# A convolution with routed experts: the front's work dealt out anew, and shared rows masked instead of blanked

### Which function is being tuned?

```python
# x [4, 512, 128], t [512, 128]
xf = rfft(layernorm(x), n=1024, axis=1); tf = rfft(t, n=1024, axis=0)
x = x + irfft(xf * tf[None], n=1024, axis=1)[:, :512]      # causal convolution along 512 rows
h = layernorm(x).reshape(2048, 128)
probs = softmax(h @ gate_w + gate_b)                        # 8 experts, the best one is used
y = probs[e] * (gelu(h @ w1[e] + b1[e]) @ w2[e] + b2[e])    # w1 128 -> 512, w2 512 -> 128
x = x + y
```

### What does the change do?

Loads: the second x load comes ahead of the second transform matrix, and four small loads move from ScalarE's queue to SyncE's. Front: VectorE, not GpSimd, sums the k0 products; GpSimd multiplies three of the four x0 parts by k1, from copies that ScalarE takes out of PSUM, and VectorE the fourth; TensorE runs the inverses of chunks 0 and 1 before it transforms x1, and VectorE's and TensorE's later work of the front is put in another order. Scratch: the blank rows behind each expert's last row are no longer written. The first row of a moving tile is held back to the last full 128 rows instead, and a row that an earlier tile has too gets an index outside the output (`mask`, `idx`), so that its store is dropped; the mask is made by one matmul and a few small operations of VectorE. SyncE asks for the w1 of the first four moving tiles before it waits for the rows.

```diff
+AHEAD = 4
...
             load_fwd(0)
             load_x(0, 0)
+            load_x(0, 1)
             load_fwd(1)
-            load_x(0, 1)
             load_x(1, 0)
             load_x(1, 1)
             sp.dma_start(inv_sb.rearrange("p a b c d -> p (a b c d)"), inv).then_inc(inv_in, 16)
+            sp.dma_start(b1_rows[:], b1.rearrange("e (c p) -> (e c) p", c=C)).then_inc(b1_in, 16)
+            sp.dma_start(gw_sb[:], gate_w).then_inc(gate_in, 16)
+            sp.dma_start(gb_sb[:], gate_b.partition_broadcast(P)).then_inc(gate_in, 16)
+            sp.dma_start(tok_sb[:], tok).then_inc(tok_in, 16)
             sp.wait_ge(blank_set, 2)
             sp.dma_start(scratch.ap().rearrange("(e r) c -> r e c", e=NE)[0:P],
                          blank[:].unsqueeze(1).to_broadcast([P, NE, ROW])).then_inc(blanks_out, 16)
-            sp.dma_start(scratch[BLANK:BLANK + P, :], blank[:]).then_inc(blanks_out, 16)
...
-            sp.wait_ge(free_done, 1)
-            for e in range(NE):
-                r = sp.value_load(freei[0:1, e:e + 1], min_val=0, max_val=BLANK - P)
-                sp.dma_start(scratch[bass.ds(r, P), :], blank[:]).then_inc(tails_out, 16)
...
+            def first_row(u):
+                return sp.value_load(tfirst[u - FIXED:u - FIXED + 1, 0:1], min_val=0, max_val=BLANK)
+            def load_rows(u, r):
+                sp.dma_start(xs[:, u, :], scratch[bass.ds(r, P), :]).then_inc(xs_in[u], 16)
+            def load_w1(u, r):
...
+                sp.wait_ge(h_psum, u - NW + 1)
...
-                    if n == 0:
-                        sp.wait_ge(tfirst_done, 1)
-                        sp.wait_ge(rows_out[1], 16 * HG)
-                        sp.wait_ge(tails_out, 16 * NE)
-                    r = sp.value_load(tfirst[n:n + 1, 0:1], min_val=0, max_val=BLANK)
-                    sp.dma_start(xs[:, u, :], scratch[bass.ds(r, P), :]).then_inc(xs_in[u], 16)
-                    sp.wait_ge(h_psum, u - NW + 1)
-                    sp.dma_start(wst[:, u % NW].rearrange("p c q -> p (c q)"),
-                                 w1[bass.ds(r // REGION, 1)].rearrange("e d f -> d (e f)")).then_inc(wst_in[u % NW], 16)
+                ahead = AHEAD if first == FIXED else 0
+                if ahead:
+                    sp.wait_ge(tfirst_done, 1)
+                    r = [first_row(u) for u in range(FIXED, FIXED + ahead)]
+                    for u in range(FIXED, FIXED + ahead):
+                        load_w1(u, r[u - FIXED])
+                    sp.wait_ge(rows_out[1], 16 * HG)
+                    for u in range(FIXED, FIXED + ahead):
+                        load_rows(u, r[u - FIXED])
+                for u in range(max(first, FIXED) + ahead, end):
+                    r = first_row(u)
+                    load_rows(u, r)
+                    load_w1(u, r)
...
+            def spectrum_out(h, kt):
+                act.wait_ge(x0k0, 2 * h + kt + 1)
+                nc.scalar.activation(x0s[:, h, kt, :], ps[:, 2 * h + kt, :], ACT.Copy).then_inc(x0_copied, 1)
+            taps_out(0)
             normalize_x(0)
-            taps_out(0)
+            taps_out(1)
             normalize_x(1)
-            taps_out(1)
...
+            inv_sqrt_x(0)
+            inv_sqrt_x(1)
+            inv_sqrt_x(2)
...
-            def add_parts(kt, term, done):
-                nc.gpsimd.tensor_tensor(pr[:, kt, term, 0], pr[:, kt, term, 0], pr[:, kt, term, 1], ALU.add
-                                        ).then_inc(done, 1)
-            for kt in range(KT):
-                pool.wait_ge(x0k0, 3 + kt)
-                add_parts(kt, 0, y0_spec[kt])
-            for kt in range(KT):
-                pool.wait_ge(x0k1, 2 * kt + 2)
-                add_parts(kt, 1, y1a_spec[kt])
+            inv_sqrt_x(3)
...
+                pool.wait_ge(x0_copied, 2 * h + kt + 1)
+                spec = x0s[:, h, kt, :].rearrange("p (r b d) -> p r b d", r=2, d=D)
...
+                nc.gpsimd.tensor_tensor(to[0], spec, re, ALU.mult)
+                nc.gpsimd.tensor_tensor(to[1], spec[:, ::-1], im, ALU.mult).then_inc(x0k1_pool, 1)
+            def add_parts(kt):
+                nc.gpsimd.tensor_tensor(pr[:, kt, 1, 0], pr[:, kt, 1, 0], pr[:, kt, 1, 1], ALU.add).then_inc(y1a_spec[kt], 1)
+            x0_times_k1(0, 0)
+            x0_times_k1(0, 1)
+            x0_times_k1(1, 0)
+            pool.wait_ge(x0k1_pool, 3)
+            add_parts(0)
...
             inv_sqrt_x1(0)
+            pool.wait_ge(tok_in, 16)
+            nc.gpsimd.tensor_copy(rows.bitcast(I32)[:, :, TOK], tok_sb[:]).then_inc(tok_set, 1)
+            pool.wait_ge(x0k1, 1)
+            add_parts(1)
             inv_sqrt_x1(1)
...
+                    to = xs.bitcast(U32)[:, t, TOK:TOK + 1] if t < FIXED else idx[:, t - FIXED:t - FIXED + 1]
...
+            stats_x(2)
+            normalize_x(1)
...
-            stats_x(2)
-            normalize_x(1)
-            stats_x(3)
...
-            for h in range(2):
-                for kt in range(KT):
-                    dve.wait_ge(x_spec, 4 * h + 2 * kt + 2)
-                    x0_times(kt, h, 0, ts[:, kt, 0]).then_inc(x0k0, 1)
+            def x0_times_k0(h, kt):
+                dve.wait_ge(x_spec, 4 * h + 2 * kt + 2)
+                x0_times(kt, h, 0, ts[:, kt, 0]).then_inc(x0k0, 1)
+            def add_x0k0(kt):
+                dve.wait_ge(x0k0, 3 + kt)
+                nc.vector.tensor_tensor(pr[:, kt, 0, 0], pr[:, kt, 0, 0], pr[:, kt, 0, 1], ALU.add).then_inc(y0_spec[kt], 1)
+            x0_times_k0(0, 0)
+            x0_times_k0(0, 1)
+            stats_x(3)
+            x0_times_k0(1, 0)
+            add_x0k0(0)
+            x0_times_k0(1, 1)
+            add_x0k0(1)
...
             dve.wait_ge(k1_done, 3)
-            for kt in range(KT):
-                for h in range(2):
-                    x0_times(kt, h, 1, k1[:, kt]).then_inc(x0k1, 1)
+            x0_times(1, 1, 1, k1[:, 1]).then_inc(x0k1, 1)
...
-                nc.vector.tensor_copy(freei[0:1, :], tot[0:1, :]).then_inc(free_done, 1)
...
+                nc.vector.scalar_tensor_tensor(cmp[:, 4], tot, float(-P), cmp[:, 1], ALU.add, ALU.mult)
+                link(nc.vector.scalar_tensor_tensor(cmp[:, 3], cmp[:, 2], float(P), cmp[:, 1], ALU.add, ALU.mult))
+                nc.vector.tensor_reduce(ecnt[:, 2:3], cmp[:, 4], AX_X, ALU.add)
+                link(nc.vector.tensor_reduce(ecnt[:, 1:2], cmp[:, 3], AX_X, ALU.add))
+                nc.vector.scalar_tensor_tensor(tfirst[:], ecnt[:, 1:2], float(BLANK), ecnt[:, 2:3], ALU.add, ALU.min).then_inc(tfirst_done, 1)
                 nc.vector.tensor_copy(usedi[0:1, :], end[0:1, NE - 1:NE])
-                link(nc.vector.scalar_tensor_tensor(cmp[:, 3], cmp[:, 2], float(P), cmp[:, 1], ALU.add, ALU.mult))
                 nc.vector.tensor_scalar(eidx[:], ecnt[:, 0:1], float(NE - 1), None, ALU.min).then_inc(eidx_done, 1)
-                link(nc.vector.tensor_reduce(ecnt[:, 1:2], cmp[:, 3], AX_X, ALU.add))
-                nc.vector.tensor_scalar(tfirst[:], ecnt[:, 1:2], float(BLANK), None, ALU.add).then_inc(tfirst_done, 1)
+                dve.wait_ge(tfirst_done, 1)
+                link(nc.vector.scalar_tensor_tensor(over[:], ecnt[:, 1:2], float(BLANK), tfirst[:], ALU.add, ALU.subtract))
+                nc.vector.tensor_scalar(overs[:], ident[:, 0:MOVING], over[:], None, ALU.mult).then_inc(overs_done, 1)
...
+            def mask_rows():
+                dve.wait_ge(mask_psum, 1)
+                link(nc.vector.tensor_scalar(mask[:], mask_ps, iota, float(B * N), ALU.is_gt, ALU.mult))
...
+                if u >= FIXED:
+                    n = u - FIXED
+                    nc.vector.tensor_tensor(idx[:, n:n + 1], xs.bitcast(I32)[:, u, TOK:TOK + 1], mask[:, n:n + 1], ALU.add)
...
-            x1_times_re(0)
+                elif t == 2:
+                    mask_rows()
             make_x1(0)
-            link(x1_times_im(0))
             make_x1(1)
             choose(0)
-            link(add_parts(0))
+            x1_times_re(0)
             weigh(0)
             place(0)
+            link(x1_times_im(0))
             choose(1)
             weigh(1)
-            dve.wait_ge(y1a_spec[0], 1)
-            nc.vector.tensor_tensor(pr[:, 0, 2, 0], pr[:, 0, 2, 0], pr[:, 0, 1, 0], ALU.add).then_inc(y1b_spec[0], 1)
+            link(add_parts(0))
             x1_times_re(1)
             place(1)
             link(x1_times_im(1))
             add_parts(1).then_inc(y1b_spec[1], 1)
+            dve.wait_ge(y1a_spec[0], 1)
+            nc.vector.tensor_tensor(pr[:, 0, 2, 0], pr[:, 0, 2, 0], pr[:, 0, 1, 0], ALU.add).then_inc(y1b_spec[0], 1)
...
-            x_normalized(pe, 4)
-            for ri in range(2):
-                x1_spectrum(0, ri)
...
+            inverse_0(0)
+            inverse_0(1)
             transposes(0)
-            pe.wait_ge(x0k1, 3)
+            x_normalized(pe, 4)
+            x1_spectrum(0, 0)
+            gate_logits(0)
+            x1_spectrum(0, 1)
+            transposes(1)
```

(102 more changed lines are left out.)

### Where does the old version spend its time?

One profiled execution on the slowest core, in us unless ns is written; L12 is line 12 of the kernel. 1 busy time (PEld: TensorE's weight loads), 2 busy tenths in 40 slices (PEclk: granted clock), 3 DMA queues, 4 the chain that ended last, 5 costly groups with the idle time before them and its releaser, 6 DMA issues.

```text
span 112.0 us, 2390 instructions
## 1 busy us (share of the span) xinstructions
PE 99.9 (89%) x611; PEld 82.8 (74%) x611; DVE 71.3 (64%) x270; ACT 38.8 (35%) x119; POOL 60.2 (54%) x70
## 2 busy tenths in 40 slices
PE   6996999999999998999889999928999999999800
PEld 6995885444476543589779999907999999999700
DVE  0059998998969994795499955443146665665500
ACT  0504893000220000030057665601446565656400
POOL 2025599996340677772177777771004636363760
PEclk9999999999999999996699999995589999999995
DMA  2979999998100011115211333268777668811110
GB/s 79 336 233 374 181 304 394 346 297 249 38 0 0 24 44 47 54 31 140 52 48 51 121 99 91 88 164 205 200 214 200 177 160 255 249 36 32 32 40 7
DMA packets 13505, 15.93 MB, mean 142 GB/s; under 512 B 2163, under 2 KB 8599, under 8 KB 13488
## 3 DMA queue, kind: packets, MB, share of 16 engines
q1 hardware_dynamic: 11376, 13.13, 41.5%
q0 software_dynamic: 1216, 2.14, 5.7%
q10 hardware_dynamic: 896, 0.48, 1.6%
HBM read 12.45 MB, written 3.67 MB: 144 GB/s over the span
## 4 chain that ended last, share of the span: by engine, by line
PE 50%; DVE 16%; SPq 10%; DMA 10%; issue 8%; POOL 1%; POOLq 1%; DVEq 0%
PE ps L633 11%; PE ps L755 10%; PE ps L765 9%; PE ps L671 9%; DMA x_sb<-in_L_attn_x_dram 6%; PE ps L692 4%; SPq L240 4%; SPq L241 3%; PE ps L687 3%; DVE pr L474 2%; DMA xs<-scratch 2%; DMA scratch<-blank 2%; PE ps L747 2%; PE ps L679 1%; SPq L250 1%
## 5 line engine op out<-in xcount | busy, mean ns | idle before, releaser
L394 POOL DMA_INDIRECT out_dram<-ob,xs x22 | 21.7, 987 | 21.4 <-DVE ob L563 18.5
L326 ACT ACTIVATE hT<-ps,b_sb 128x128 f32<-128x128 f32 x88 | 25.1, 367 | 21.5 <-PE ps L755 21.5
L755 PE MATMUL ps<-xsT,wst 128*128 128x128 f32 x176 | 25.4, 291 | 1.1 <-DVE xsT L577 1.1
L755 PEld LDWEIGHTS ps<-xsT,wst 128*128 128x128 f32 x176 | 23.1, 205 | 1.6 <-DVE xsT L577 1.5
L765 PE MATMUL ps<-w_sb,hT 128*128 (+1 forms) x176 | 23.9, 282 | 0.0
L374 POOL DMA_INDIRECT scratch<-rows,slot x16 | 16.6, 1034 | 13.1 <-DVE slot L528 8.8
L765 PEld LDWEIGHTS ps<-w_sb,hT 128*128 128x128 f32 x176 | 22.2, 198 | 0.0
L671 PE MATMUL ps<-pr,inv_sb 128*128 128x512 f32 x40 | 18.1, 599 | 0.4 <-DVE pr L474 0.4
L633 PE MATMUL ps<-xn,fwd_sb 128*128 128x256 f32 (+1 forms) x48 | 14.6, 453 | 1.0 <-DVE xn L434 1.0
L671 PEld LDWEIGHTS ps<-pr,inv_sb 128*128 128x128 f32 x40 | 7.4, 190 | 9.4 <-issue 8.1
L633 PEld LDWEIGHTS ps<-xn,fwd_sb 128*128 128x128 f32 x48 | 8.8, 190 | 4.3 <-issue 2.4
(11 more groups left out here) (90 smaller groups left out, 110.1 us busy)
## 6 DMA issues: line engine op xcount, KB each, us to landing
wst<-in_L_ffn_w_dram SPq DMA_DIRECT2D x22, 256.0 KB, 3.4
xs<-scratch SPq DMA_DIRECT2D x22, 66.0 KB, 2.7
x_sb<-in_L_attn_x_dram SPq DMA_DIRECT2D x4, 256.0 KB, 6.6
scratch<-blank SPq DMA_DIRECT2D x9, 66.0 KB, 11.6
scratch<-blank SPq DMA_DIRECT2D x1, 528.0 KB, 10.4
fwd_sb<-in_fwd_dram SPq DMA_DIRECT2D x2, 256.0 KB, 4.0
inv_sb<-in_inv_dram SPq DMA_DIRECT2D x1, 512.0 KB, 7.8
b_sb<-in_L_ffn_b_dram SPq DMA_DIRECT2D x1, 512.0 KB, 10.9
```

The costliest lines, as they stand in the source:

```text
L326: nc.scalar.activation(hT[:, par, c, :], ps[:, 4 + par, c * P:(c + 1) * P], ACT.Gelu, bias=b1_sb[:, one(e), c]).then_inc(h_done, 1)
L394: nc.gpsimd.indirect_dma_start(out=out, out_offset=bass.IndirectOffsetOnAxis(ap=xs.bitcast(U32)[:, t, TOK:TOK + 1], axis=0), in_=ob[:, t % ...
L755: last = nc.tensor.matmul(ps[:, 4 + u % 2, c * P:(c + 1) * P], wst[:, u % NW, c, :], xsT[:, u % NX, :], start=True, stop=True)
```

### How fast was the old version?

| | |
|---|---|
| median of 3 runs | 115.24 us |
| profiled execution, its own time | 113.79 us |
| span of the profile | 112.0 us |
| granted TensorE clock, mean | 0.943 of full speed |
| PE busy | 99.9 us (89%) |
| DVE busy | 71.3 us (64%) |
| POOL busy | 60.2 us (54%) |
| ACT busy | 38.8 us (35%) |

### What did the forecast say?

TensorE was taken as the bound ahead of the expert tiles. 115.2 + 4.2 (front) - 0.8 (back) = 118.6 us with the clock falling, 115.2 if it stays up; between them 116.5 us, range 111 to 121.

### What happened to the run time?

New time over old: 1.059, so slower.

The changed kernel takes 120.41 us (median of 10 runs, 119.46 to 122.65); the kernel before, run beside it, takes 113.64 us. The ratio is 1.059, with a 95% interval of 1.055 to 1.064: slower by 5.9%, 6.8 us. The profiled executions are 112.0 and 119.0 us long.

A forecast was written before the change was run, and what follows sets the result against it.

The forecast's parts named there:

- the fast side: Whole kernel: faster, chance 0.27; VectorE reaches the second sum near 39 us and the boundary keeps full clock, 111 us.
- two cases: Where the moving tiles begin: TensorE's clock falls as before, 118.6 us in all, or stays up, 115.2 us.
- The front's cost: Ahead of the expert tiles: the inverses of both blocks end at 51.3 us, 4.2 us later than before.
- TensorE now waits for the first sum and again for the second, about 2.9 us together.: Front: TensorE waits for VectorE's two k0 sums, reckoned at 1.2 us each; the x1 transform comes later.
- a half clock at the second standstill: Front: standing still near 40 us could halve the clock of the inverses, for 121 us; not in the sum.
- Both blocks' inverses are still to run: End of the front: behind VectorE's second sum at about 43.9 us, 7.4 us of inverses in place of 3.7.
- The back: Break behind the fixed tiles: 0.8 us less without the blank stores, 3.4 us more if the clock stays up.
- The rival: Front, from the experiments: GpSimd's products and VectorE's sums hold one another up; 113.5 us or more with the order restored; no chance given.

### Why was the prediction wrong?

The kernel became slower by 6.8 us (113.64 to 120.41) because of the order of its front, all the work ahead of the transposition of the third chunk. TensorE, which had been busy from 10.7 to 47 us almost without a break, came to its inverses before VectorE had their inputs. It stood still for 5.05 and 3.18 us and ran part of the inverses at half clock afterwards. With the order of the front put back on all engines, the gate weights computed ahead of the second sum, and everything else of the change kept, the kernel took 110.39 us, less than the 114.43 us of the kernel before beside it.

- **The direction** was right by a hair. The forecast was 116.5 us, slower by 1.1% against the 115.24 us then known, with even the fast side given 0.27. It was made by taking a middle between two cases; the range (111 to 121) held the time only at its edge.
- **The front's cost was put at 4.2 us and was 11.2 us.** This is the term that failed, and its parts can be told one by one. They sum up as -0.8 (earlier start) + 5.05 (first standstill) + 2.2 (first inverses at half clock) + 2.8 (second standstill, 3.18 in place of 0.36) + 1.4 (last inverses at half clock, 8.83 in place of 7.4), which is 10.7; the 0.5 us left are smaller waits.
- **"TensorE now waits for the first sum and again for the second, about 2.9 us together."** It waited 5.05 us. In both kernels TensorE waits for `gwc_done`, the gate weights, ahead of the first inverse, and VectorE computes them behind its k0 products. The change put the two sums in front of that computation; the prediction reckoned from the sums and passed over that wait. With the gate weights moved ahead of the second sum, the waits were 1.63 and 1.21 us, 2.84 together. That this meets the 2.9 is in part luck: the forecast took 1.2 us for each sum, and the second took 2.13 us there, held up by a multiplication of GpSimd. Putting the x1 transform back in the gap on TensorE alone gained nothing (120.40 us), since x1's normalisation had been moved back too.
- **The clock was counted as a risk, not as the likely case.** The prediction gave 121 us for a half clock at the second standstill only and kept it out of the sum. The kernel before had shown the case: TensorE stood for 1.68 and 0.70 us where its moving tiles begin and ran at 0.52 of full clock behind it. With some 3 us of standing still forecast on the engine that bounds the kernel, the half clock belonged in the sum. Here it cost 2.2 and 1.4 us.
- **"Both blocks' inverses are still to run"** behind the last sum, and VectorE as the bound there, were right. The second standstill and the two blocks' inverses behind it are what the prediction described, 5.5 us later than it said (49.4 for 43.9), since everything ahead had slipped. With block 0 finished first, and nothing else changed, the wait of 3.18 us became 0.26 and 0.36 us, the front ended 3.2 us earlier and the kernel took 118.29 us. With that and the early gate weights together it was 113.79 us.
- **The back** (the scratch and the expert tiles) was put at 0.8 us if the clock fell where the moving tiles begin and 4.2 if it stayed up. The changed kernel's trace shows 4.2 us less from the end of the front to the end of the kernel, with the clock up, but that it is the same number is luck. The way through the fixed tiles to the moving ones became 0.15 us shorter, not 0.8: TensorE stands 0.37 us less, and the mask's matmul takes 0.2 us ahead of that. The clock's staying up brought 2.8 us, not 3.4. The remaining 1.3 us are in no term: the kernel before also ran at half clock for a while ahead of the first expert tile, and the changed kernel did not. With the change of the scratch and the tiles alone and the old front the kernel took 111.58 us against 114.34. The trace of it has the clock down and shows no gain from its first moving tile on; where those 2.8 us come from stays open. That TensorE would still stand there, because VectorE finishes the last fixed tile first, was right: 1.63 and 0.38 us in the changed kernel.

The rival, that GpSimd's products and VectorE's sums block one another, is true as an observation and is not the main cause: the fastest kernel of all has both sums slowed. It has a part in the first standstill, about 1 us of the 5.05 by an estimate from the second sum's 2.20 us in place of 1.23.

### What carries over to other kernels?

Where one engine is busy without a break, ask of each reordering what that engine will do while it waits. Read every wait in front of its next instruction, the small ones too, and look where in the other engine's order its signal is given: here one operation of 0.15 us behind a sum cost 2.2 us of standing still, and about 2 us more through the clock. Work without urgent inputs (here the x1 transform) belongs in front of work that waits for another engine. And where an engine waits for two inputs in turn, let it use the first while the second is being made.

### What did the runs show of the hardware?

**Behind a short standstill TensorE's clock often halves, not always, and it halves without one too.** A standstill of 5.05 or 3.18 us, in every trace that has one, was followed by a stretch at half clock (0.50 from 22.65 to 27.0 us in the changed kernel). With 2.25 us there was one too (eight matmuls in 5.40 instead of 3.68 us). 1.63 and 1.21 us with 1.96 us of matmuls between them was not followed by one. Where the moving tiles begin, 1.63 and 0.38 us were followed by 2.07 us for eight matmuls in one kernel and by 1.16 us in others, in two of which the next tile's eight took 2.08. And in the kernel that took 110.39 us, eight matmuls of the second expert tile took 2.07 us behind waits of no more than 0.38 and 0.52 us (timeline, TensorE):

```profile
56.85 0.41 PE L753 MATMUL ps<-oh,misc_sb 128*128 128x32 f32 x2 [0.52 <-DVE oh L557]
...
57.88 2.07 PE L820 MATMUL ps<-xsT,wst 128*128 128x128 f32 x8
```

The Trainium skill's page "TensorE: Matmul & The Clock Gate", Part 1, says that half rate is the state of an idle engine and that activity releases it; the traces agree as far as the release goes, with 2.4 GHz again some 4 to 6 us after work resumed. In the seven kernels with the new scratch and tiles, the way from the end of the front to the end of the kernel took 60.8 to 63.7 us, by where such stretches fell. So two kernels with nearly equal waits can differ by 1 to 3 us, and a comparison is safer by the time at which a stage ends than by the total.

**VectorE and GpSimd took turns.** VectorE's sum of two SBUF operands took 1.23 us, and 2.20 us when a GpSimd multiplication was running as it began. GpSimd's multiplication took 1.26 us alone and 2.25 us when it began beside such a sum. In the changed kernel (timeline, VectorE and GpSimd):

```profile
17.66 1.23 DVE L522 TENSOR_TENSOR pr<-pr 128x1024 f32<-128x1024 f32 x1
17.77 2.25 POOL L389 TENSOR_TENSOR pr<-x0s,k 128x512 f32<-128x512 f32 x1
...
19.98 1.25 POOL L390 TENSOR_TENSOR pr<-x0s,k 128x512 f32<-128x512 f32 x1
20.12 2.20 DVE L522 TENSOR_TENSOR pr<-pr 128x1024 f32<-128x1024 f32 x1
```

Each time the one that began second ended about one full operation later, while VectorE's products out of PSUM kept their 0.68 us beside GpSimd. An operation on 128x4 was held up likewise, 1.17 us in place of 0.17, until GpSimd's sum was done (in the kernel that took 110.39 us). The Trainium skill's page "SBUF — State Buffer", section "SBUF: two separate sides", describes this as an exclusive lock on a port pair that the two engines share, held for a whole instruction and taken among others by a VectorE operation with two SBUF inputs; the trace agrees for the sums.
